# Six layers on one core: token scales inside the ternary feed-forward's first product, ternary rounding on ScalarE, convolution taps on VectorE

## The diff under test

The three vector memsets at the stage's start go to GpSimd, the gates move into VectorE's stream between the first layer's split and its residual addition, and a square root on a spare tile is put on ScalarE behind the exponentials. All 42 base taps are on VectorE: six between the evictions of the first product, 22 ahead of the rounds, 14 within them. The outer products move ahead of the input's transposes. Both ternary weights are rounded on ScalarE by adding a large constant and taking the sign of what is left; w1 is kept as fp32r instead of bf16, and w2 is loaded, measured and rounded during the convolution. In the feed-forward the token scale and the weights' mean go into the quantized input, which is then split in two fp32r parts; the hidden tiles are read from PSUM by ScalarE (middle tap and bias) and VectorE (left and right tap, in place); magnitudes are taken by ScalarE and merged pairwise; the second quantization works on pairs of tiles. The diff, cut to its core:

```diff
-        mixed = s.sb("mixed", [P, KT, TOK], F32)
+        mixed = keep["conv"].mixed
...
+            convolution_gates(nc, keep["conv"], dve)
...
+    def magnitudes(self, act, i, aside):
         act.wait_ge(self.loaded[i], 16)
-        self.nc.scalar.activation(self.pieces[1][i], self.pieces[0][i], ACT.Abs, accum_out=self.sums[:, i:i + 1]).then_inc(self.summed, 1)
...
-    def scale(self, act, i):
+    def round(self, act, i):
+        act.wait_ge(self.signed, 2)
         act.wait_ge(self.averaged, 2)
-        self.nc.scalar.activation(self.pieces[0][i], self.pieces[0][i], ACT.Copy, scale=self.inverse[:]).then_inc(self.scaled, 1)
-    def round(self, eng, ops, counted, first, k):
-        i = first + k // 2
-        if k % 2 == 0:
-            eng.wait_ge(self.scaled, i + 1)
-            ops.tensor_scalar(self.pieces[0][i], self.pieces[0][i], 1.0, -1.0, ALU.min, ALU.max).then_inc(counted, 1)
-        else:
-            eng.wait_ge(counted, k)
-            ops.tensor_scalar(self.pieces[1][i], self.pieces[0][i], MAGIC, MAGIC, ALU.add, ALU.subtract).then_inc(counted, 1)
+        self.nc.scalar.activation(self.raw_pieces[i], self.raw_pieces[i], ACT.Identity, scale=self.inverse[:],
+                                  bias=self.magic[:, 0:1]).then_inc(self.rounded, 1)
+    def cut(self, act, i):
+        act.wait_ge(self.rounded, i + 1)
+        self.nc.scalar.activation(self.pieces[i], self.raw_pieces[i], ACT.Sign, bias=self.magic[:, 1:2]).then_inc(self.cut_n, 1)
...
+    @block.gpsimd
+    def _(pool):
+        nc.gpsimd.memset(c.padded[:], 0.0).then_inc(c.taps_zero, 1)
+        nc.gpsimd.memset(c.wc[:], 0.0).then_inc(c.zeroed, 1)
+        nc.gpsimd.memset(c.vs[:], 0.0).then_inc(c.zeroed, 1)
+        nc.gpsimd.memset(c.table[:], 1.0).then_inc(c.zeroed, 1)
...
         nc.scalar.activation(sig2[:, 0, :], alpha2[:], ACT.Exp, scale=-1.0).then_inc(expd, 1)
+        act.wait_ge(zeroed, 3)
+        nc.scalar.activation(c.table[:], c.table[:], ACT.Sqrt)
...
-        taps = [(t, tap) for tap in range(MAXTAPS) for t in range(KT) if t != POOL_TILE and tap < TAPS[t]]
         beside = KT * RANK - 2
-        FIRST_TAPS, LATER_TAPS = taps[:-beside], taps[-beside:]
+        EARLY_TAPS = [[(0, 0), (0, 1)], [(0, 2), (1, 0)], [(1, 1), (1, 2)], []]
+        begun = [tap for taps in EARLY_TAPS for tap in taps]
+        rest = [(t, tap) for tap in range(MAXTAPS) for t in range(KT) if tap < TAPS[t] and (t, tap) not in begun]
+        rest.sort(key=lambda at: at[0] == KT - 1)
+        FIRST_TAPS, LATER_TAPS = rest[:-beside], rest[-beside:]
+        BEFORE = len(begun) + len(FIRST_TAPS)
...
+        @block.sync
+        def _(sp):
+            sp.wait_ge(projected, KT)
+            sp.wait_ge(outer, KT)
+            for i in range(w2.PIECES):
+                w2.load(sp, I["L0_ffn_w2"], i)
...
-            t = POOL_TILE
-            for tap in range(TAPS[t]):
-                out = acc[:, t, :] if tap == 0 else term[tap % 2][:]
-                if tap >= 3:
-                    pool.wait_ge(pool_sum, tap - 2)
-                nc.gpsimd.tensor_scalar(out, window(t, tap), based[:, t, tap:tap + 1], None, ALU.mult).then_inc(pool_term, 1)
-                if tap >= 1:
-                    pool.wait_ge(pool_term, tap + 1)
-                    if tap >= 2:
-                        pool.wait_ge(pool_sum, tap - 1)
-                    nc.gpsimd.tensor_tensor(acc[:, t, :], acc[:, t, :], term[tap % 2][:], ALU.add).then_inc(pool_sum, 1)
-            pool.wait_ge(pool_sum, TAPS[t] - 1)
+            pool.wait_ge(normed_n, NORM_ALL)
+            pool.wait_ge(c.small_in, 48)
             for t in range(KT):
                 nc.gpsimd.tensor_tensor(x[:, t, :], x[:, t, :], b_out[:], ALU.add).then_inc(added, 1)
...
         def _(act):
             after(act, done)
+            for t in range(KT):
+                act.wait_ge(outer, t + 1)
+                nc.scalar.copy(G[t], ps_b[:, t, :].rearrange("p (r d) -> p r d", r=RANK)).then_inc(G_n, 1)
             act.wait_ge(normed_n, NORM_EPS)
             nc.scalar.activation(stats[2][:, 1, :], stats[2][:, 0, :], ACT.Sqrt).then_inc(rooted, 1)
...
-            for i in range(w1.PIECES):
-                w1.scale(act, i)
+            for i in range(w1.PIECES + 1):
+                if i < w1.PIECES:
+                    w1.round(act, i)
+                if i >= 1:
+                    w1.cut(act, i - 1)
+            act.wait_ge(w1.cut_n, w1.PIECES)
...
+                if 1 <= i <= w2.PIECES:
+                    w2.magnitudes(act, i - 1, c.aside[:])
+                if W2_ROUND <= i < W2_ROUND + w2.PIECES:
+                    w2.round(act, i - W2_ROUND)
...
             n = 0
-            for t, tap in FIRST_TAPS:
+            for t in range(KT):
+                dve.wait_ge(projected, t + 1)
+                nc.vector.tensor_scalar(xp[:, t, EDGE:EDGE + TOK], ps_b[:, t, :], b_in[:, t:t + 1], None, ALU.add).then_inc(xp_n, 1)
+                if t == 0:
+                    dve.wait_ge(w_lo, 2 * KT)
+                    dve.wait_ge(gates, 5 + 2 * KT)
+                for at_tile, tap in EARLY_TAPS[t]:
+                    dve.wait_ge(xp_n, 3 + at_tile)
+                    base_tap(n, at_tile, tap)
+                    n += 1
+            dve.wait_ge(xp_n, 2 + KT)
+            for t, tap in FIRST_TAPS[:MEAN_AFTER]:
+                base_tap(n, t, tap)
+                n += 1
+            w1.mean(dve, ps_a[:, KT - 1, 0:1])
+            for t, tap in FIRST_TAPS[MEAN_AFTER:]:
...
-                if i >= KT * RANK - 2 * w1.PIECES:
-                    w1.round(dve, nc.vector, w1.rounded, 0, i - KT * RANK + 2 * w1.PIECES)
+                if i == W2_MEAN + 1:
+                    w2.mean(dve, ps_b[:, 2, 0:1])
...
         def _(pe):
             after(pe, done)
+            pe.wait_ge(wc_in, 16 * 8)
+            pe.wait_ge(gates, 5 + KT)
+            for t in range(KT):
+                for r in range(RANK):
+                    ins = nc.tensor.matmul(ps_b[:, t, P * r:P * r + P], wc[:, t, r, :], va[:, t, r, :], start=True, stop=True)
+                ins.then_inc(outer, 1)
             pe.wait_ge(normed_n, NORM_ALL)
             for k in range(KT):
                 for t in range(KT):
                     ins = nc.tensor.transpose(ps_a[:, k, P * t:P * t + P], normed[:, t, P * k:P * k + P], ident[:])
                 ins.then_inc(turned, 1)
             pe.wait_ge(w_lo, KT)
+            pe.wait_ge(G_n, KT)
...
@@ ternary_ffn @@
+            w2.cut(act, 0)
             act.wait_ge(normed_n, NORM_EPS)
             nc.scalar.activation(stats[2][:, 1, :], stats[2][:, 0, :], ACT.Sqrt).then_inc(rooted, 1)
+            for i in range(1, w2.PIECES):
+                w2.cut(act, i)
+            for t in range(KT):
+                act.wait_ge(turned, t + 1)
+                nc.scalar.copy(xt[0][:, :, tokens(t)], turns(t)).then_inc(xt_hi, 1)
             act.wait_ge(small_in, 32)
+            act.wait_ge(w1.cut_n, w1.PIECES)
+            for m in range(HT + 3):
                 if m < HT:
+                    act.wait_ge(h_full, m + 1)
+                    nc.scalar.activation(h[:, m, :], ps_b[:, m % 4, :], ACT.Identity, bias=conv_b[:, m:m + 1],
+                                         scale=conv_w[:, m, 1:2]).then_inc(middle_n, 1)
+                if 2 <= m < HT + 2:
+                    act.wait_ge(right_n, m - 1)
+                    nc.scalar.activation(h[:, m - 2, :], h[:, m - 2, :], ACT.Silu).then_inc(silu_n, 1)
+                if m >= 3:
+                    pair, i = divmod(m - 3, PAIR)
+                    act.wait_ge(silu_n, m - 2)
+                    if pair >= 3:
+                        act.wait_ge(most_n, pair - 2)
+                    target = size[pair % 2] if pair else most
+                    nc.scalar.activation(target[:, i, :], h[:, m - 3, :], ACT.Abs).then_inc(size_n, 1)
+            act.wait_ge(made, 1)
+            for i, (start, end) in enumerate(CUTS):
+                act.wait_ge(clip_n, i + 1)
+                nc.scalar.activation(hq[:, start:end, :], h[:, start:end, :], ACT.Identity, bias=unmagic[:]).then_inc(hq_n, 1)
...
+            factors(q1, KT, w1.mean_abs[:])
             nc.vector.memset(unmagic[:], -MAGIC).then_inc(made, 1)
+            for t in range(KT + 1):
+                if t < KT:
+                    nc.vector.tensor_scalar(normed[:, t, :], normed[:, t, :], q1[:, 3, t:t + 1], MAGIC, ALU.mult, ALU.add).then_inc(xq_n, 1)
+                if t >= 1:
+                    dve.wait_ge(xq_n, 1 if t == 1 else 2 * t - 2)
+                    nc.vector.tensor_scalar(normed[:, t - 1, :], normed[:, t - 1, :], MAGIC, q1[:, 4, t - 1:t], ALU.subtract, ALU.mult).then_inc(xq_n, 1)
             for t in range(KT):
+                dve.wait_ge(xt_hi, t + 1)
+                nc.vector.tensor_tensor(xt[1][:, :, tokens(t)], turns(t), f32(xt[0][:, :, tokens(t)]), ALU.subtract).then_inc(xt_lo, 1)
+            def left(m):
+                dve.wait_ge(middle_n, m + 1)
```

(147 more changed lines are left out.)

198 lines of the change are left out of this document (57 added, 141 removed).

## The program it belongs to

```python
# dynamic convolution, per head h, k = 3, 3, 7, 7, 11, 11, 21, 21 taps
x_proj = x @ W_in.T + b_in
c = x_h @ Wc[h]
dyn = einsum('bnr,rk,rd->bnkd', c, A[h, :, :k], V[h])          # r = 4
K_hat = sigmoid(alphas[h]) * dyn + (1 - sigmoid(alphas[h])) * base[h, :k]
o_h = einsum('bnkd,bnkd->bnd', K_hat, windows(x_h, k))
out = concat(o_h) @ W_out.T + b_out
# ternary feed-forward, hidden 2048
act_quant(x):    s = 127 / max|x| per token;  clip(round(x * s), -128, 127) / s
weight_quant(w): s = 1 / mean|w|;             clip(round(w * s), -1, 1) / s
h = act_quant(x) @ weight_quant(w1).T
h = silu(depthwise_conv(h, 3 taps along tokens) + conv_b)
out = act_quant(h) @ weight_quant(w2).T
```

## The kernel as it stood

| | us |
|---|---|
| median of 3 runs | 1791.82 (1790.3 to 1793.33) |
| the profiled execution, its own time | 1793.95 |
| its span | 1792.2 |
| VectorE ends x of the first layer | 1162.7 |
| first tap on VectorE | 1198.64 |
| x of the convolution layer ready | 1272.9 |
| first product of the feed-forward starts | 1291.83 |
| last maximum over the hidden tiles ends | 1358.03 |
| last addition of the feed-forward ends | 1385.4 |

### One profiled run, no edit

The page is one execution under the profiler, slowest core; times in us unless marked ns, Lnnn a source line. Parts: engine busy times, 40 slices in busy tenths (PEclk is TensorE's granted clock), DMA queues, the critical chain, the costliest instruction groups (busy, mean ns, idle before and its releaser), DMA issues. The chain is left out here.

```text
span 1792.2 us, 23836 instructions
## 1 busy us (share of the span) xinstructions
PE 1559.9 (87%) x8181; PEld 897.2 (50%) x8184; DVE 1352.3 (75%) x3156; ACT 1146.1 (64%) x2166; POOL 326.1 (18%) x303
## 2 busy tenths in 40 slices
PE   6799999999998899999999999676634669789797
PEld 5466666666664344444444444353412545543676
DVE  3477777777778699999999999759777475487442
ACT  3466666666666799999999999362373325476331
POOL 3332422423321100000000000254042510310000
PEclk9899999999998799999999999888766768879999
DMA  5433334334331754454454542510200640360320
GB/s 161 145 142 126 113 138 142 131 107 140 142 118 71 166 135 119 127 132 122 129 127 124 130 124 77 172 79 1 95 0 2 165 105 1 101 148 1 118 95 24
DMA packets 103692, 192.27 MB, mean 107 GB/s; under 512 B 9108, under 2 KB 13236, under 8 KB 103060
## 3 DMA queue, kind: packets, MB, share of 16 engines
q1 hardware_dynamic: 103572, 190.75, 36.4%
HBM read 123.38 MB, written 51.42 MB: 98 GB/s over the span
## 5 line engine op out<-in xcount | busy, mean ns | idle before, releaser
L526 ACT ACTIVATE mix_probs<-l0x_bank 128x512 f32<-128x512 f32 x1024 | 509.2, 629 | 26.5 <-PE l0x_bank L587 26.5
L371 DVE CUSTOM_DVE_ANT_0 cm_above<-l0x_bank,cm_above 128x256 f32<-128x256 f32 x1024 | 372.8, 421 | 127.1 <-ACT cm_above L318 126.6
L560 DVE TENSOR_TENSOR mix_psums<-mix_psums,mix_probs 128x2048 f32<-128x2048 f32 x192 | 440.1, 2292 | 21.0 <-ACT mix_probs L526 1.3
L318 ACT ACTIVATE cm_above<-l0x_bank 128x512 f32<-128x512 f32 x512 | 280.1, 601 | 126.6 <-PE l0x_bank L403 126.2
L587 PE MATMUL l0x_bank<-l0x_qs,mix_ks 98*128 98x512 f32 x1024 | 282.4, 418 | 8.8 <-DMA l0x_qs<-mix_nm 8.6
L587 PEld LDWEIGHTS l0x_bank<-l0x_qs,mix_ks 98*128 98x128 f32 x1024 | 183.9, 189 | 174.1 <-ACT mix_probs L526 82.4
L606 PE MATMUL l0x_bank<-mix_probs,mix_v 128*32 128x512 f32 x2048 | 247.0, 600 | 0.0
L41 PE MATMUL l0x_bank<-cm_wv,cm_ctx 128*128 128x512 f32 x768 | 214.5, 415 | 0.0
L41 PE MATMUL l0x_bank<-cm_ctx,cm_wk 128*128 128x512 f32 x768 | 210.6, 411 | 1.4 <-DVE prep_q_lo L272 1.4
L41 PEld LDWEIGHTS l0x_bank<-cm_wv,cm_ctx 128*128 128x128 f32 x768 | 135.6, 190 | 54.8 <-issue 31.4
L41 PEld LDWEIGHTS l0x_bank<-cm_ctx,cm_wk 128*128 128x128 f32 x768 | 134.8, 188 | 54.5 <-issue 31.1
(11 more groups left out here) (352 smaller groups left out, 1868.1 us busy)
## 6 DMA issues: line engine op xcount, KB each, us to landing
mix_ks<-ctx_keys SPq DMA_DIRECT2D x192, 256.0 KB, 4.1
ctx_keys<-cm_k_cut SPq DMA_DIRECT2D x32, 1024.0 KB, 4.3
cm_ctx_raw<-ctxT SPq DMA_DIRECT2D x32, 512.0 KB, 6.7
ctx_values<-cm_v SPq DMA_DIRECT2D x16, 1024.0 KB, 5.4
mix_v<-ctx_values SPq DMA_DIRECT2D x64, 256.0 KB, 2.6
w_raw<-L_ffn_w SPq DMA_DIRECT2D x8, 1024.0 KB, 9.8
gu_raw<-L_ffn_w_gate SPq DMA_DIRECT2D x3, 1024.0 KB, 5.2
gu_raw<-L_ffn_w_up SPq DMA_DIRECT2D x3, 1024.0 KB, 5.2
```

Source lines behind the costliest of these rows:

```text
L318: nc.scalar.activation(above[n % MX_SLOTS][:], bank[:, b:b + 2, HALF:], ACT.Relu).then_inc(max_cut, 1)
L371: nc.vector.tensor_tensor_reduce(out=rest, in0=bank[:, b + j, 0:HALF], in1=rest, scale=1.0, scalar=-FAR, op0=ALU.add, op1=ALU.max, accum_o ...
L526: nc.scalar.activation(probs[n % NPROBS][:, j, t, :], bank[:, i % RING, :], ACT.Exp, scale=SCALE).then_inc(ring_read, 1)
L560: nc.vector.tensor_tensor(total[:], total[:], p[:, :, t, :], ALU.add).then_inc(tile_added, 1)
```

## Timing with the edit

Faster: a run takes 2.4% less time than it did.

The changed kernel takes 1748.37 us (median of 4 runs, 1745.77 to 1751.72) against 1792.57 us for the kernel before (median of 4, 1790.3 to 1793.75). The ratio is 0.9756, 95% interval 0.9733 to 0.9778: 44 us less, or 40 to 48 us by the interval. The profiled execution has a span of 1744.0 us against 1792.2 us, 48.2 us less.

| stretch | before us | after us | difference |
|---|---|---|---|
| up to the stage's first transfer (unchanged code) | 1137.1 | 1135.0 | -2.1 |
| to the first layer's x | 25.6 | 25.4 | -0.2 |
| to the normalised input of the convolution | 9.7 | 6.8 | -2.9 |
| to the first of the sixteen rounds on VectorE | 45.1 | 42.4 | -2.8 |
| the rounds, to VectorE's last split | 49.6 | 38.9 | -10.8 |

A forecast was written before the change was run, and what follows sets the result against it. The prediction took both changed stages to be set mainly by VectorE, with other engines in its way. From 1791.8 us it took 18 us for the convolution and 28 us for the feed-forward: 1746 us, range 1734 to 1759.

The forecast's parts named there:

- The feed-forward's loop: Feed-forward, first weight product to last maximum: 66 us before, forecast 43 us with start and tail, pace 2.15 us per hidden tile.
- the prediction's account of where the gain comes from: Feed-forward: the 66 us pass with strided maxima of 3.64 us, padded evictions of 0.69 us and GpSimd's late rounding.
- Quantizing with two passes: Ahead of the feed-forward's loop: two passes instead of three and no column product, so it begins 4 to 5 us earlier.
- The way to the rounds: Convolution, ahead of its sixteen rounds: taps and other work moved off the chain let the rounds begin some 6 us earlier.
- The limit that was named: Convolution: rounds begin no more than 6 us earlier, because ScalarE has eight passes of 1.9 us before its first eviction.
- The rounds: Convolution's sixteen rounds: about 38 us instead of 49.6 us, with TensorE and VectorE at 2.1 to 2.3 us a round.
- The convolution's sum: Convolution stage: earlier start of the rounds and shorter rounds together give -18 us, at worst -11.
- GpSimd's taps cost more than they save: Convolution: GpSimd's eleven taps slow VectorE, whose tap takes 0.75 us once GpSimd is quiet, against 16.97 us for 14.
- The way to a slower kernel: Doubled first product at half clock, engines waiting in turn, 3.8 us a tile, rounds starved by ScalarE: 1798 us; slower 0.01.

## Review

### Why the prediction was right, and where it missed

The forecast was 1746 us, 18 us from the convolution and 28 us from the feed-forward; 1748.37 us were measured. That the sum came so near is in part luck, as two misses were opposite: the two traces give 12.8 us for the convolution and 30.6 us for the feed-forward.

**The main cause.** Most of the gain is the feed-forward's loop, from its first weight product to the last maximum, which fell from 66.2 to 40.4 us. Some 17 of these 25.8 us belong to the ternary rounding of the second weights, w2, which the change takes out of the loop: with only the scaling, clipping and rounding of w2 left out of the kernel before, the kernel took 1774.07 us, 12 to 23 us less than before by the interval, and the loop 47.2 us. Two traces with these passes in the same loop and the same full clock at its start have 64.1 us, 16.9 us more; the 66.2 us of the kernel before hold another 2.1 us of half clock at the start. Within the convolution, where ScalarE now does w2's four magnitude and four scaling passes, they cost little: with the convolution changed alone, and w2 still in the feed-forward, that stage took 120.7 us instead of 123.1 us by the traces, and with only the four scaling passes left out the changed kernel took 1746.04 us instead of 1748.37 us, a difference within the intervals. The remainder of the loop's gain, 8.5 us between 47.2 us and the 38.7 us that the new loop took in two traces where it too started at full clock, goes with less work per tile: VectorE was busy for 41.5 us of the 47.2 us, and is for 31.0 us of the 38.7 us. No run separates the parts of this remainder.

**The feed-forward's loop, forecast at 43 us: right, a little long.** It took 40.4 us. The pace was forecast at 2.15 us a tile, a little above the 1.95 us of VectorE's two taps and half a merge and the 1.9 us of TensorE's eight matmuls; it is 1.98 us where merges run, and 1.71 us at the tiles ahead of them, where ScalarE works without a gap and sets it. With half of the first product left out the pace stayed the same (3.97 us for two tiles), so the doubled product lies beside VectorE and costs at its first tiles alone. But the prediction's account of where the gain comes from (strided maxima, padded evictions, GpSimd's late rounding) missed the largest single piece: four scaling passes of w2 on ScalarE, which held the loop at 3.73 us a tile, and six rounding passes on VectorE, five of them where VectorE set the pace, so that they add up. They cost 8.5 us up to the first strided maximum and 3.9 us up to the second; GpSimd's rounding, which the prediction did name, cost 4.6 us in the two last merges.

**Quantizing with two passes, forecast to begin the loop 4 to 5 us earlier: slightly too much.** From the convolution's x to the first weight product it is 15.4 us instead of 18.9 us, 3.5 us less. The four passes that take w2's sign on ScalarE stand in this stretch and cost nothing: ScalarE waits 2.26 us for TensorE behind them.

**The way to the rounds, 6 us earlier: right.** Counted from the stage's first transfer the rounds begin at 74.6 us instead of 80.4 us. Zeroing, gates and table load off the chain gave 3.1 us up to the normalised input. Behind it, with the outer products out of the way and the taps done earlier, it was another 2.8 us; no run separates these. The limit that was named, ScalarE's eight passes over w1 ahead of its first copy, holds: VectorE stands idle for 6.29 us while ScalarE finishes them. The page "ScalarE: Activation LUTs" of the Trainium skill (What ACT_TABLE_LOAD costs) adds about 93 ns for each per-partition scalar of an activation. The trace agrees: over 2048 elements ScalarE took 1.91 us with none (w1's magnitudes), 1.99 us with one and 2.08 us with two.

**The rounds, forecast at 38 us: right.** They took 38.9 us instead of 49.6 us. TensorE works through them without a gap from the third on, mostly at 2.18 us a round, with 0.8 us for w2's sum between two of them.

**The convolution's sum, forecast at -18 us and -11 us at worst: mis-sized, -12.8 us.** The step that failed is the stage's end, for which the sum kept the time of before. In both kernels the stage's end hangs on TensorE's output product, 48 matmuls in 11.5 us that follow its last round: the first sum starts 9.5 us after the product began in the kernel before and 9.4 us after it in the changed one. In the kernel before, VectorE was rounding weights meanwhile, its last split (the low half of the product's input) ended 6.8 us into the product, and only 2.75 us of waiting were left. With those eight rounding passes gone the last split ends 10.8 us sooner after the rounds' start, but the product begins only 6.8 us sooner, behind the last round and a copy of ScalarE, and VectorE waits 6.65 us for the sum. That is 3.9 us more, and with it 16.7 us become 12.8 us. When the convolution's part was made alone, the kernel took 1778.26 us, 13.7 us less than before (8 to 18 us by the interval), and the stage 15.1 us less by the trace.

**GpSimd's taps cost more than they save: half right.** In the kernel before, with these taps on VectorE, the trace shows 5.4 us less in the stage, but the kernel took 1793.16 us over ten runs, no gain. In the changed kernel with the taps back on GpSimd the time was 1748.31 us, the same: the rounds are slowed by 3.4 us, but VectorE waits for ScalarE ahead of them either way, and the bias addition no longer meets VectorE's first taps. As a reason for the measured gain this step is not borne out.

**The way to a slower kernel did not come about.** It assumed the doubled product at half clock and 3.8 us a tile. One tile was made so, and the granted clock over the loop was 0.88 instead of 0.58; TensorE was busy for 31.3 us of 40.4 us, where it had been busy for 23.1 us of 64.7 us with gaps of up to 5.4 us between its tiles.

### What to carry to other kernels

Passes that prepare a later stage's weights are priced by the loop they stand in: in this loop, whose engines wait for each other, passes on two engines at different iterations added up to some 17 us although each engine had idle time in all, and a stretch where ScalarE had room took over the work that replaces them for 2.4 us. When a stage's limiting engine gets less work, count anew from where the next engine's closing work begins, and not only from its last input: here 3.9 us of the expected gain were given back at the stage's end. Work moved off GpSimd is worth little where the slowed engine waits for another one anyway. And before two loops are compared, compare the granted clock over their first tiles: it made 1.7 to 2.1 us of difference here between traces of the same loop.

### What the runs showed that was not expected

The same code moves with the clock that is granted: the 128 matmuls of the feed-forward's first product took 31.34 us in the changed kernel's trace, and 29.53 us in the trace with the eleven taps back on GpSimd, where the first tile ran at full clock. A shorter product did not shorten the kernel (1748.33 us against 1748.37 us): in the trace with half the matmuls in the loop the granted clock was 0.82 instead of 0.88 there and 0.74 instead of 0.79 in the stretch behind it, which took 1.0 us more. And GpSimd's 6.14 us bias addition, moved into a stretch that looked idle, met VectorE's first taps there, and the first four took 1.1 to 1.6 us instead of 0.5 to 0.75 us.
